# The stretch ahead of attention written as a stage of its own: blocks 0 to 3 normalised in pairs, the first head products placed behind the values' convolution

### Which function is being tuned?

```python
def _L0_attn_ref(x, conv_w, conv_b, wq, bq, wk, bk, wv, bv, wo, bo, proj_w, proj_b):
    xp = jnp.pad(x, ((0, 0), (2, 0), (0, 0)))           # x is 2 x 2048 x 256
    qkv = lax.conv_general_dilated(xp, conv_w, window_strides=(1,), padding='VALID',
                                   dimension_numbers=('NWC', 'WIO', 'NWC')) + conv_b
    q, k, v = jnp.split(qkv, 3, axis=-1)                # 64 wide each
    qb = q.reshape(N * BLOCKS, block_len, WIDTH)        # blocks of 128 tokens; kb and vb alike
    qh = jnp.einsum('bsd,dhk->bshk', qb, wq) + bq       # 8 heads of 64; kh and vh alike
    scores = jnp.einsum('bqhk,bshk->bhqs', qh * scale, kh)
    scores = jnp.where(causal[None, None], scores, -1e9)
    attn = jax.nn.softmax(scores, axis=-1)
    ctx = jnp.einsum('bhqs,bshk->bqhk', attn, vh)
    mha_out = jnp.einsum('bqhk,hko->bqo', ctx, wo) + bo
    return mha_out.reshape(N, T, WIDTH) @ proj_w + proj_b
...
# ffn: 8 experts, top 2 of softmax(h @ router_w.T), silu(gate) * up, down projection, weighted sum
x = x + 0.5 * ffn(layernorm(x))
x = x + attn(layernorm(x))
x = x + 0.5 * ffn(layernorm(x))
return x
```

### What does the change do?

The turns now begin at 0 on VectorE, ScalarE and TensorE, and a function `ramp` on each of them does what turns -5 to -1 did. Blocks 0 and 1 have their statistics taken one after the other and then share one logarithm, exponent and Newton step; so do blocks 2 and 3. The transposes, the copy of the high part and the subtraction for the low part each take two blocks at once (the transposes of blocks 2 and 3 stand in turn 0). The first convolution of the values stands right behind the first of the queries and keys, and the first head products behind both. In turn 0 VectorE reduces the maxima of the scores before its Newton step, no longer after. The matmuls that nobody reads are 25 before the ramp and 4 behind the first transposes, where they were 36, 12 and 5. GpSimd keeps its turns from -8 on.

```diff
+        def pair_of_rows(part, p):
+
+            return part[:, p, :, TAPS - 1:XT].rearrange("p c (b n) -> p b c n", b=2)
+
+        def two_turned():
+
+            return A[:, :].rearrange("p (b c n) -> p b c n", b=2, c=DC)
...
+                def turned_pair(p):
+                    a.wait_ge(t["xT"], 2 * p + 2)
+                    a.activation(pair_of_rows(xT_hi, p), two_turned(), ACT.Copy).then_inc(t["xT_hi"], 2)
+
+                def ramp():
+                    for p in range(2):
+                        a.wait_ge(t["before"], 2 * p + 2)
+                        a_steps.did(a.activation(lnvar[:, :], moments[:, p, :, 1], ACT.Ln, bias=eps[:, 0:1]))
+                        a_steps.wait()
+                        a.activation(arstd[:, :], lnvar[:, :], ACT.Exp, scale=-0.5).then_inc(t["seed"], 2)
+                        a.wait_ge(t["rstd"], 2 * p + 2)
+                        after(a, t["xT"], 2 * p)
+                        for q in range(2):
+                            a.activation(ha[:, q, :], x_tile(2 * p + q), ACT.Identity, bias=shift[:, q:q + 1],
+                                         scale=arstd[:, q:q + 1]).then_inc(t["normed"], 1)
+                        if p == 0:
+                            turned_pair(0)
+
                 def turned(i):
+                    if i == 0:
+                        turned_pair(1)
...
+                    if b < 4:
+                        ins = v.tensor_tensor(pair_of_rows(xT_lo, p), two_turned(), pair_of_rows(xT_hi, p).bitcast(F32),
+                                              ALU.subtract)
+                        v.sem_inc(t["xT_lo"], 1)
...
+                def ramp():
+                    def sums(b, at_u, slot):
+                        add_experts(t, b, b % PAIRS, 16 * TOPK * (b // PAIRS + 1))
+                        st.did(v.bn_stats(astats[:, slot, :], x_tile(b)))
+                        st.wait()
+                        v.sem_inc(passed_dve, 1)
+                        v.bn_aggr(moments[:, at_u, slot, :], astats[:, slot, :]).then_inc(t["before"], 1)
+
+                    sums(0, 0, 0)
+                    sums(1, 0, 1)
+                    root_of(moments[:, 0, :, :], 2, 2)
+                    sums(2, 1, 0)
+                    turned_low(-2)
+                    sums(3, 1, 1)
+                    queries(0)
+                    root_of(moments[:, 1, :, :], 4, 2)
+                    sums(4, 1, 0)
+                    evict(-1)
...
+                def root_of(m, n, more):
+                    v.wait_ge(t["seed"], n)
...
-                    if there(i + 3) and i < 0:
-                        turned_low(i)
...
+                    if i > 0 and (there(i + COMBINE - 1) or there(i - 3)):
                         root(i)
                     if there(i):
                         v.wait_ge(t["scores"], i + 1)
                         v.tensor_reduce(nmax[:, u % 2, :], SS[:, :].rearrange("p (h s) -> p h s", s=P), AX.X, ALU.max,
                                         negate=True).then_inc(t["max"], 1)
+                    if i == 0:
+                        root(i)
...
-            RAMP = {-3: 12, -2: 5}
...
+                def turn_rows(p):
+                    pe.wait_ge(t["normed"], 2 * p + 2)
+                    after(pe, t["xT_lo"], 2 * p)
+                    for b in range(2):
+                        for c in range(DC):
+                            x = pe.transpose(A[:, (b * DC + c) * P:(b * DC + c + 1) * P],
+                                             ha[:, b, c * P:(c + 1) * P], ident[:, :])
+                    x.then_inc(t["xT"], 2)
...
+                def convolve_qk(p):
+                    pe.wait_ge(t["xT_lo"], 2 * p + 2)
+                    after(pe, t["qkv"], p)
...
+                def ramp():
+                    turn_rows(0)
+                    keep_clock(F[:, :], 4)
+                    convolve_qk(0)
+                    convolve_v(0)
+                    head_products(0)
...
-                    if there(i + 3):
+                    if i == 0:
+                        turn_rows(1)
+                    elif there(i + 3):
...
-                    if i in RAMP:
-                        keep_clock(F[:, :], RAMP[i])
...
-            keep_clock(F[:, :], 36)
+            keep_clock(F[:, :], 25)
...
```

More of the change, by code:

```diff
@@ L462, in placed, with turns @@
             return before if before and before[1] == 4 else None
-        def turns(turn, last=TAIL_TURN):
-            for i in range(FIRST_TURN, last):
+        def turns(turn, first=0, last=TAIL_TURN):
+            for i in range(first, last):
                 turn(i)
@@ L770, in turn @@
                                 in_=hr[:, q, :], in_offset=None).then_inc(t[f"sent{q}"], 16)
-                turns(turn, LAST_TURN - 1)
+                turns(turn, FIRST_TURN, LAST_TURN - 1)
                 return turn
@@ L838, in attention @@
                 t = T
+                def turned_pair(p):
[14 more added lines that the diff above has]
+                            turned_pair(0)
                 def turned(i):
+                    if i == 0:
+                        turned_pair(1)
+                        return
                     b, at_b = i + 3, TAPS - 1 + (i + 3) % 2 * P
@@ L849, in turn @@
                     u = i % GROUP
-                    if there(i + 3) and i < 0:
-                        turned(i)
                     if there(i + COMBINE - 1) or there(i - 3):
@@ L880, in turn @@
                                          ACT.Copy).then_inc(t[done], 1)
-                    if there(i + 3) and i >= 0:
+                    if there(i + 3):
                         turned(i)
@@ L926, in attention @@
                 a.wait_ge(projb, PROJB_AT)
+                ramp()
                 turns(turn)
@@ L1409, in turned_low @@
                     v.wait_ge(t["xT_hi"], b + 1)
-                    ins = v.tensor_tensor(xT_lo[:, p % 2, :, at_b:at_b + P],
-                                          A[:, 0:D].rearrange("p (c n) -> p c n", c=DC),
-                                          xT_hi[:, p % 2, :, at_b:at_b + P].bitcast(F32), ALU.subtract)
+                    if b < 4:
+                        ins = v.tensor_tensor(pair_of_rows(xT_lo, p), two_turned(), pair_of_rows(xT_hi, p).bitcast(F32),
+                                              ALU.subtract)
+                        v.sem_inc(t["xT_lo"], 1)
+                    else:
+                        ins = v.tensor_tensor(xT_lo[:, p % 2, :, at_b:at_b + P],
+                                              A[:, 0:D].rearrange("p (c n) -> p c n", c=DC),
+                                              xT_hi[:, p % 2, :, at_b:at_b + P].bitcast(F32), ALU.subtract)
                     if b % 2:
@@ L1429, in last_picks, with queries @@
                     pick(*PICKS[i])
+                def ramp():
[15 more added lines that the diff above has]
+                    evict(-1)
+                def queries(p):
+                    v.wait_ge(t["conv"], 2 * p + 1)
+                    v.tensor_tensor(qk[p % 2], B[:, 0:2 * P],
+                                    convb_sb[:, 0:1].to_broadcast([P, 2 * P]), ALU.add).then_inc(t["qk"], 1)
                 def root(i):
-                    u = i % GROUP
-                    m = moments[:, (u - 1) % 2, :, :]
-                    v.wait_ge(t["seed"], i - FIRST_RSTD + 1)
+                    root_of(moments[:, (i - 1) % 2, :, :], i - FIRST_RSTD + 1, 1)
+                def root_of(m, n, more):
+                    v.wait_ge(t["seed"], n)
                     st.did(v.scalar_tensor_tensor(out=at[:, :], in0=arstd[:, :], scalar=-0.5, in1=arstd[:, :],
@@ L1444, in root @@
                     v.scalar_tensor_tensor(out=shift[:, :], in0=m[:, :, 0], scalar=-1.0, in1=arstd[:, :],
-                                           op0=ALU.mult, op1=ALU.mult).then_inc(t["rstd"], 1)
+                                           op0=ALU.mult, op1=ALU.mult).then_inc(t["rstd"], more)
                 def add_context(i):
@@ L1460, in turn @@
                     if qk_pair(i) is not None:
[L1461 to L1464, removed]
-                        turned_low(i)
-                    if there(i + COMBINE - 1) or there(i - 3):
+                        queries(qk_pair(i))
+                    if i > 0 and (there(i + COMBINE - 1) or there(i - 3)):
                         root(i)
@@ L1490, in turn @@
                                         ).then_inc(t["mhaT"], 1)
-                    if there(i + 3) and i >= 0:
+                    if there(i + 3):
                         turned_low(i)
-                    if there(i + 1) and i < 0:
-                        evict(i)
                     if there(i + COMBINE):
@@ L1506, in turn @@
                                             ALU.mult).then_inc(t["norm"], 1)
-                    if there(i + 1) and i >= 0:
+                    if there(i + 1):
                         evict(i)
@@ L1805, in bank_read @@
                     pe.sem_inc(passed_pe, 1)
+                def turn_rows(p):
```

(30 more changed lines are left out.)

### Where does the old version spend its time?

How to read it: one execution, slowest core, us unless ns; L and a number is a source line. 1 busy time by engine, 2 the same in 40 slices (tenths; PEclk the granted TensorE clock), 3 DMA queues, 4 the chain that set the end, 5 groups by cost and what they waited for, 6 DMA issues and landing times. The chain is left out here.

```text
span 786.5 us, 18935 instructions
## 1 busy us (share of the span) xinstructions
PE 682.6 (87%) x5223; PEld 596.4 (76%) x5255; DVE 521.5 (66%) x1839; ACT 492.0 (63%) x1734; POOL 338.9 (43%) x361
## 2 busy tenths in 40 slices
PE   4998899999987889987887978889777899999954
PEld 3975799999983778876675757767557799999843
DVE  6688466666666677775656765856777577777653
ACT  5776566666663578776665756776643466666643
POOL 4201544444415544455564545452535444454500
PEclk9999899999999999999999989999989999999969
DMA  9931355544422211112121111110223544444279
GB/s 310 291 111 31 107 145 142 145 128 129 125 84 81 69 36 47 34 49 61 50 74 42 56 60 61 35 62 8 81 68 103 148 145 131 125 122 129 83 286 354
DMA packets 60423, 85.49 MB, mean 109 GB/s; under 512 B 10032, under 2 KB 46387, under 8 KB 60340
## 3 DMA queue, kind: packets, MB, share of 16 engines
q1 hardware_dynamic: 47332, 49.73, 20.9%
q0 software_dynamic: 13008, 34.69, 14.3%
HBM read 45.77 MB, written 37.44 MB: 106 GB/s over the span
## 5 line engine op out<-in xcount | busy, mean ns | idle before, releaser
L1738 PE MATMUL CC<-w_hi,turned_parts 128*128 x568 | 174.9, 350 | 3.6 <-issue 3.6
L717 POOL DMA_INDIRECT shared<-h_rows,tok_i x71 | 70.2, 988 | 116.5 <-issue 58.9
L1738 PEld LDWEIGHTS CC<-w_hi,turned_parts 128*128 128x128 f32 x568 | 105.1, 192 | 4.4 <-issue 4.4
L750 POOL TENSOR_TENSOR pr<-pr,prec 128x1024 f32<-128x1024 f32 x31 | 58.8, 1896 | 105.9 <-DVE prec L1500 105.7
L734 POOL DMA_INDIRECT y_rows<-shared,y_dest x71 | 70.0, 985 | 77.1 <-DVE y_dest L1303 59.9
L1738 PE MATMUL CC<-w_lo,turned_parts 128*128 x284 | 92.9, 327 | 0.0
L796 ACT ACTIVATE shared<-CC 128x176 f32<-128x176 f32 x142 | 45.2, 319 | 75.9 <-PE CC L1738 65.5
L887 ACT ACTIVATE pr<-SS,nmax 128x128 f32<-128x128 f32 x256 | 90.5, 402 | 0.2 <-DVE nmax L1470 0.2
L767 POOL DMA_INDIRECT h_regions<-h_store,dest x64 | 63.4, 991 | 54.1 <-DVE dest L1390 36.7
L1284 DVE TENSOR_TENSOR shared<-shared,CC 128x176 f32<-128x176 f32 x142 | 47.9, 338 | 50.9 <-ACT shared L796 32.3
L758 POOL DMA_INDIRECT yg<-y_rows,slot_i x64 | 62.5, 977 | 38.6 <-DMA y_rows<-shared 15.5
(11 more groups left out here) (365 smaller groups left out, 2110.1 us busy)
## 6 DMA issues: line engine op xcount, KB each, us to landing
yg<-h_regions SPq DMA_DIRECT2D x71, 129.0 KB
y_rows<-shared SPq DMA_DIRECT2D x71, 128.0 KB
w_lo<-y_rows SPq DMA_DIRECT2D x9, 512.0 KB, 7.8
x_sb<-in_x_dram SPq DMA_DIRECT2D x8, 512.0 KB, 7.6
out_dram<-x_sb SPq DMA_DIRECT2D x16, 256.0 KB, 6.1
w_hi<-y_rows SPq DMA_DIRECT2D x7, 512.0 KB, 11.7
w_lo<-in_gupT_dram SPq DMA_DIRECT2D x2, 1408.0 KB, 12.6
shared<-tile_oh SPq DMA_DIRECT2D x32, 64.0 KB
```

Source lines behind the costliest of these rows:

```text
L717: pool.indirect_dma_start(out=rows[:, s % RING, 0:D], out_offset=None, in_=h_dram[:, :], in_offset=bass.IndirectOffsetOnAxis(ap=tok_i[:, s ...
L750: pool.tensor_tensor(pr[:, q, :, :], pr[:, q, :, :], prec[:, q, :].unsqueeze(2).to_broadcast([P, NH, P]), ALU.mult).then_inc(t["norm"], 1)
L1738: i = pe.matmul(CC[:, 512 * (u % 2):512 * (u % 2) + GU], rows_part[:, u % 2, c * P:(c + 1) * P], weights, start=(n == 1), stop=(n == 3 * DC))
```

### What were the times without the change?

| | |
|---|---|
| median of 3 runs | 790.43 us (787.96 to 793.98) |
| the profiled execution's own time | 788.26 us |
| its span | 786.5 us |
| PE busy | 682.6 us (87%) |
| DVE busy | 521.5 us (66%) |
| ACT busy | 492.0 us (63%) |
| POOL busy | 338.9 us (43%) |
| mean granted clock of TensorE | 0.958 |

### What was expected?

The prediction took the ramp to hang on latency, from block through convolution and swap to scores, with no engine full. Terms 1.8 + 2.3 - 1.0 gave 3.1 us earlier first scores, nearly all kept: 787.5 us, range 783.5 to 791.5.

### Did it help?

Run time stayed within half a per cent, up by 0.37%.

The changed kernel takes 795.74 us (median of 31 runs, 790.55 to 800.36); the kernel before, timed beside it, 792.33 us (31 runs, 787.9 to 797.68). The ratio is 1.0037, with a 95% interval of 1.0019 to 1.0055: slower by 0.4%, small but clear of the noise. The ratios here are estimates from all runs and not quotients of the two medians, so they differ a little: the medians lie 3.4 us apart, the ratio stands for 2.9 us. The profiled execution took 796.77 us, its span is 795.0 us, its mean granted clock 0.938 where the one of before had 0.958.

What follows compares the result with a forecast made beforehand.

Steps and rivals of the forecast that it cites:

- The 3.1 us that were to be won at the first scores: Ramp up to the first scores: normalisation 1.8 plus swap 2.3 minus low clock 1.0 us, nearly all kept.
- Normalising blocks in pairs brings the first convolution forward by 1.8 us: First addition to first convolution, 10.95 us before: counted in pairs it takes about 9.1, winning 1.8 us.
- Fewer unread matmuls let the clock fall, 1 us lost in that convolution: TensorE stands some 5 us until the first transposes, so the first convolution may start at low clock: 1 us lost.
- The values' convolution leaves the path, the head products and their eviction put back 0.6 us, and the 2.3 us that remain are nearly all kept: Wait for the swapped copy: hides the 2.93 us values' convolution; head products and eviction return about 0.6, winning 2.3 us.
- My strongest way to the other side: Low clock through both convolutions and head products, blocks 2 and 3 delaying the second convolution: loses 3 us net, about 793.

### Why was the prediction wrong?

The prediction was 787.5 us (783.5 to 791.5), 3 us faster than before. Measured were 795.74 us against 792.33, 3.4 us slower.

Times below are of one profiled execution each and, where two kernels are set side by side, counted from the load of ScalarE's activation table just ahead of the ramp. "First scores" means VectorE's first reduction of their maxima.

**The main cause.** The 3.1 us that were to be won at the first scores did not arrive: these came at 30.05 us where the kernel before had 29.95. The restructured ramp runs beside the gathers of the next blocks, and the low clock follows its waits. With the gathers of blocks 4 to 8 left out of both kernels, the first scores came 2.9 us earlier with the change (26.6 against 29.5 us), close to the forecast 3.1. The first convolution was only 0.8 us ahead in this pair; the rest was won behind it. In the ramp the gathers cost the changed kernel 3.5 us up to its first scores and the kernel before 0.5 us. The whole times point the same way: 791.17 against 795.22 us without them, quotient 0.9944 (about 0.990 to 0.999), and a ratio of 1.0037 with them. They are the weaker evidence, because the kernel before became 0.34% slower when its gathers were left out, behind its ramp and for a reason that is not known.

**Normalising blocks in pairs brings the first convolution forward by 1.8 us: right.** From the first addition to the first convolution the changed kernel took 9.52 us instead of 10.95; from the table load the convolution starts 1.64 us earlier (16.81 against 18.45). The 2.87 us that ScalarE stood before the copy of block 0 are 1.33.

**Fewer unread matmuls let the clock fall, 1 us lost in that convolution: right in size.** It took 3.5 us from the start of its first to the end of its last matmul instead of 2.4. But it was not the term that decided. With the unread matmuls put back to the old counts the changed kernel stayed at 1.0042 of the kernel before, and with more than that at 1.0037. That the lower clock is exactly half is read from the rows: the granted share in the ramp is 0.50 or 1.00, but for stretches in which it switches. The Trainium skill, TensorE: Matmul & The Clock Gate, section Part 1: The HAM clock gate, says that the gate knows only these two states, and the traces agree.

**The values' convolution leaves the path, the head products and their eviction put back 0.6 us, and the 2.3 us that remain are nearly all kept: this is the step that failed.** The prediction took the wait for the swapped copy and the answer of VectorE as fixed lengths. From the start of the first convolution to the end of the scores of block 0 the kernel before took 11.45 us and the changed one 13.08:

| from the traces, us | before | after |
|---|---|---|
| the first convolution of queries and keys | 2.39 | 3.50 |
| from their bias addition to the head products (swapped copy) | 3.21 | 3.68 |
| from the head products to the end of their eviction | 1.48 | 3.31 |
| from there to the first matmul of the scores | 2.74 | 0.06 |
| the scores | 1.17 | 2.08 |

So moving the convolution away did give 2.7 us, as forecast. But the head products and their eviction took 1.8 us longer, because VectorE was told of the head products 1.9 us after they had ended; the copy took 0.5 us longer, and the scores, at 1.2 GHz, 0.9 us longer. Together with the 1.1 us of the first convolution that is 4.3 us, and it used up the 2.7 us and the 1.64 us of the pairs. The clock was then at 1.2 GHz until about 269 us, behind two waits of TensorE of 1.92 and 2.12 us, and over the second convolution too: 2.1 us behind at the second reduction.

Why just the changed kernel meets the gathers: their issue on GpSimd follows VectorE's additions. By the table load those of blocks 5 and 6 start 2.5 us earlier, as the pairs are done sooner. Those of blocks 7 and 8 start 4.2 us earlier (at 256.17 us of its span, before at 259.68), because the addition of block 4 now stands ahead of the eviction of the head products (254.05 us) where it stood behind it (257.82 us). So they run over the head products and their eviction, in which the kernel before issued one last gather and then none for 2.16 us. To put this addition back behind the eviction would have tested it; no run did.

**How much of the 3.4 us is the ramp's is not shown.** The lag of 2.1 us at the second reduction shrinks to 0.4 us at the eighth (87.5 against 87.1 us) and is 1.0 us at the twelfth (124.3 against 123.3). The rest of the difference arises later, and there the executions scatter: in the nine that were profiled the last reduction lies between 330.3 and 337.9 us, and variants of either kernel stand at both ends. The ratio itself reaches from 1.5 to 4.4 us. Nor is the late signal needed for a loss: in the changed kernel with the head products put back ahead of the values' convolution, and in the one with the unread matmuls put back, the eviction followed at once, and they measured 1.0031 (0.9995 to 1.0067) and 1.0042 (1.0017 to 1.0067).

**A rival, that the new order of convolution and head products loses by itself, found no support.** Moved alone in the kernel before it measured 0.9996 (0.9958 to 1.0035), and undone alone in the changed kernel 1.0031; the intervals are as wide as the loss, so a small share is not excluded. The order has a limit of its own. In the kernel before, VectorE has its own steps behind the eviction of the head products and reaches the first reduction at 261.1 us, so scores that end 2.9 us earlier gain 1.0 us, and the rest turns into idle time before the second convolution, which then ran at 1.2 GHz.

**My strongest way to the other side named the low clock and the late pair of blocks 2 and 3, 793 us.** The low clock did come, up to the second convolution, with waits of TensorE ahead of it that the forecast did not have. That the late pair holds up the second convolution no trace shows: it followed the matmuls before it without a gap.

What stays open: which part of the gathers' work delays the copy and the signals (the issue on GpSimd or the packets), how the 3.5 us divide between late signals, the longer copy and the low clock, and what makes the later turns differ.

### What carries over to other kernels?

When a stretch that hangs on latency is tightened, look at what its progress releases on the DMA side: here an addition moved ahead of an eviction let four gathers go over the short waits that the new order depends on. A gap filled on one engine is worth only the time until the next engine in the chain is ready; price it at that engine. Matmuls issued to hold the clock won nothing here, because a longer wait (4.95 us in the kernel with the most of them) still came ahead of the second convolution. And read how far a lead or a lag at one mark lasts before giving it a share of the whole time: 2.1 us at the second block were 0.4 us at the eighth.

### What did the runs show of the hardware?

- A semaphore raised by a matmul can arrive late. In the ramps it came 1.9 us late for the head products (changed kernel), 2.3 us for the first transposes (kernel before, the 2.87 us of idle ScalarE) and 3.8, 3.3 and 2.7 us for scores, transposes and head products together with 42 unread matmuls, all three released within 0.2 us of each other at 262.1 us, in the midst of the landings of a gather. With the gathers of blocks 4 to 8 left out no such delay over 0.5 us stood between 250 and 265 us of the changed kernel. In the old kernel without them 2.5 us still stood before the copy of block 0, from 244.17 to 246.65 us; but the gathers of blocks 0 to 3 are still in that run, the last issued until 244.7 us and landing at 246.2 to 246.6. So every one of these delays has a gather in flight beside it. That a gather causes the delay is not shown by this; many signals beside gathers came at once, such as that of the changed kernel's first convolution (ended at 252.94 us, read at 252.97). The Trainium skill, Perfetto Trace Analysis, section Summary: the profiler window per engine type, says that the profile's end of a matmul is an estimate and that the travel of its semaphore is not in it; for most signals of these ramps the two lie within some hundredths of a microsecond, and these delays are about a hundred times that or more.
- The swapped copy, 64 KB, took 2.7 us from the bias addition to its reader in both kernels without gathers beside it, 3.2 us in the kernel before and 3.7 us in the changed one with them.
- In each of the nine profiles some part of the ramp ran at 1.2 GHz, and where one gap was filled (more unread matmuls, or the values' convolution) another stretch behind a later wait of 2.6 to 5 us ran at 0.50.
